# Four layer norms whose input is centred by the weight matrix in front of them, in a five-stage image block

## The diff under test

The centring matrix moves into the weights. The columns of four weight matrices (tokenizer projection, attention output, second feed-forward matrix, holographic output) are centred once over the output features, on VectorE, and two biases once with a one-column matmul. The tokenizer also adds its pooled part through the centring matrix where it used the identity. So what reaches attention n1 and n2, feed-forward n1 and holographic n2 has mean zero over the features. These four norms drop the centring matmul; their square and their product read SBUF where they read PSUM. Attention n3 and holographic n1 keep it.

```diff
+def centre_columns(nc, dve, S, src, dst, small, name):
+
+    halves = src.rearrange("p (m c) -> p m c", m=2)
+    nc.vector.tensor_reduce(small[:, 0:2], halves, AX.X, ALU.add).then_inc(S[name + "_s"], 1)
+    dve.wait_ge(S[name + "_s"], 1)
+    nc.vector.tensor_scalar(small[:, 2:4], small[:, 0:2], 1.0 / C, None, ALU.mult).then_inc(S[name + "_m"], 1)
+    dve.wait_ge(S[name + "_m"], 1)
+    nc.vector.tensor_tensor(dst.rearrange("p (m c) -> p m c", m=2), halves, small[:, 2:4].unsqueeze(2).broadcast_to([P, 2, C]),
+                            ALU.subtract).then_inc(S[name + "_c"], 1)
...
 # tokenizer
+        pe.wait_ge(S["wp_c"], 1)
...
-            mm(ps[:, PROJ, 0:TOK], W("tok_wp"), z[:, p * TOK:(p + 1) * TOK], start=True, stop=False)
-            mm(ps[:, PROJ, 0:TOK], K("ident"), base[:, p * TOK:(p + 1) * TOK], start=False, stop=True).then_inc(S["pj"], 1)
+            mm(ps[:, PROJ, 0:TOK], wpc[:, :], z[:, p * TOK:(p + 1) * TOK], start=True, stop=False)
+            mm(ps[:, PROJ, 0:TOK], K("centre"), base[:, p * TOK:(p + 1) * TOK], start=False, stop=True).then_inc(S["pj"], 1)
...
 # Norm
+    def square_of(self, src, s):
+
+        self.nc.scalar.activation(self.sq[s], src, ACT.Square).then_inc(self.S[self.name + "_sq"], 1)
+
+    def scale_of(self, dve, src, n, s, out):
+        dve.wait_ge(self.S[self.name + "_r"], n + 1)
+        self.nc.vector.tensor_tensor(out, src, self.r[s], ALU.mult).then_inc(self.S[self.name + "_x"], 1)
...
 # attention, TensorE
+        pe.wait_ge(S["wo_c"], 1)
-            if step == 0:
-                pe.wait_ge(S["n3_x"], past(SLOTS * i + s - (SLOTS - 1)))
-                n1.centre(h(i, s), s)
...
-                mm(area(ps, s, 3), W("at_wo"), ao[s], start=True, stop=True).then_inc(S["wo"], 1)
-            if step == 14:
-                pe.wait_ge(S["o1"], SLOTS * i + s + 1)
-                n2.centre(o1[s], s)
+                mm(area(ps, s, 3), woc[:, :], ao[s], start=True, stop=True).then_inc(S["wo"], 1)
...
 # attention, ScalarE
             if step == 0:
-                n1.square(act, SLOTS * i + s, s)
+                act.wait_ge(S["n3_x"], past(SLOTS * i + s - (SLOTS - 1))).then_inc(S["held"], 1)
+                n1.square_of(h(i, s), s)
...
             if step == 14:
-                n2.square(act, SLOTS * i + s, s)
+                act.wait_ge(S["o1"], SLOTS * i + s + 1)
+                n2.square_of(o1[s], s)
...
 # attention, VectorE: scale -> scale_of(h) at step 2, scale_of(o1) at step 15
...
 # routed feed-forward, TensorE
+        mm(ps[:, 0, 0:1], K("centre"), W("ff_b2"), start=True, stop=True).then_inc(S["b2p"], 1)
+        pe.wait_ge(S["b2c"], 1)
+        pe.wait_ge(S["w2_c"], 1)
...
             if step == 9:
-                pe.wait_ge(S["o"], SLOTS * i + s + 1)
-                n1.centre(o[s], s)
-            if step == 9:
                 n1.variance(pe, SLOTS * i + s, s)
...
 # holographic, TensorE (the bias the same way as above)
-            if step == 14:
-                pe.wait_ge(S["o"], SLOTS * i + s + 1)
-                n2.centre(o[s], s)
+                mm(area(ps, s, 3), woc[:, :], nb[s], start=True, stop=True).then_inc(S["wo"], 1)
...
 # holographic, ScalarE
+        act.wait_ge(S["boc"], 1)
...
             if step == 14:
-                n2.square(act, SLOTS * i + s, s)
+                act.wait_ge(S["o"], SLOTS * i + s + 1)
+                n2.square_of(o[s], s)
```

More of the change, by code:

```diff
@@ L238, in tokenizer @@
     wqs = sb("tok_wqs", P)
+    wpc, wp_small = sb("tok_wpc", P), sb("tok_wp_small", 4)
     wks, wvs = kq[:, 0:P], kq[:, P:2 * P]
@@ L251, in tokenizer @@
     shared = nc.dram_tensor("tok_shared", (2, P, CH), F32, kind="Internal").ap()
-    names = ("prep_dve prep_pe prep_act prep2_pe prep2_act half quarter eighth pooled sq mean mean2 varq low0 var rstd qc qcs qsq qv qr qn qq qs base "
+    names = ("wp_s wp_m wp_c prep_dve prep_pe prep_act prep2_pe prep2_act half quarter eighth pooled sq mean mean2 varq low0 var rstd qc qcs qsq qv qr qn qq qs base "
              "kx kq scored s1 top shifted exp den rden er share vx zmul zadd zred pj tok free")
@@ L678, in _ @@
         V.tensor_scalar(wqs[:, :], W("tok_wq"), lnq16, None, ALU.mult).then_inc(S["prep_dve"], 1)
+        centre_columns(nc, dve, S, W("tok_wp"), wpc[:, :], wp_small, "wp")
         def key(m, s, c):
@@ L861, in attention @@
              + Norm.names("n1", "n2", "n3") +
-             " tn kv qsq qv qm qr qn ksq kss ksm kr kn v kpvp kpt vp sc mx sh ex den rden w wt wts ao aos wo o1 hb o3")
+             " held wo_s wo_m wo_c tn kv qsq qv qm qr qn ksq kss ksm kr kn v kpvp kpt vp sc mx sh ex den rden w wt wts ao aos wo o1 hb o3")
     def sb(name, cols):
@@ L875, in attention @@
     ao, o1, hb, o3 = sb("ao", UT), sb("o1", UT), sb("hb", UT), sb("o3", UT)
+    woc = ctx.enter_context(nc.sbuf_tensor("at_woc", [P, P], F32))
+    wo_small = ctx.enter_context(nc.sbuf_tensor("at_wo_small", [P, 4], F32))
     sp_ = ctx.enter_context(nc.sbuf_tensor("at_softplus", [P, 8], F32))
@@ L1007, in stage @@
             if step == 7:
-                act.wait_ge(S["o3"], past(SLOTS * i + s - (SLOTS - 1)))
+                act.wait_ge(S["o3"], past(SLOTS * i + s - (SLOTS - 1))).then_inc(S["held"], 1)
                 A(hb[s], h(i, s), ACT.Identity, bias=W("L0_attn_b2")).then_inc(S["hb"], 1)
@@ L1033, in _ @@
         V = nc.vector
+        centre_columns(nc, dve, S, W("at_wo"), woc[:, :], wo_small, "wo")
         x = W("L0_attn_scale")
@@ L1046, in stage @@
             if step == 2:
-                n1.scale(dve, SLOTS * i + s, s, xn[s])
+                n1.scale_of(dve, h(i, s), SLOTS * i + s, s, xn[s])
             if step == 4:
@@ L1083, in stage @@
             if step == 15:
-                n2.scale(dve, SLOTS * i + s, s, xn[s])
+                n2.scale_of(dve, o1[s], SLOTS * i + s, s, xn[s])
             if step == 16:
@@ L1099, in routed_ffn @@
     STEPS, BEHIND = 13, 6
-    S = Sems(nc, ctx, "ff", Norm.names("n1") + " hs wb wbs dg wc gt eq cnt f fr ft fts " + " ".join(f"hid{s} g{s}" for s in range(SLOTS)) + " y yf o")
+    S = Sems(nc, ctx, "ff", Norm.names("n1") + " w2_s w2_m w2_c b2p b2c hs wb wbs dg wc gt eq cnt f fr ft fts " + " ".join(f"hid{s} g{s}" for s in range(SLOTS)) + " y yf o")
     def sb(name, cols):
@@ L1109, in routed_ffn @@
     g = sb("g", 2 * MH * UT)
+    w2c = ctx.enter_context(nc.sbuf_tensor("ff_w2c", [P, P], F32))
+    w2_small = ctx.enter_context(nc.sbuf_tensor("ff_w2_small", [P, 4], F32))
+    b2c = ctx.enter_context(nc.sbuf_tensor("ff_b2c", [P, 1], F32))
     junk = ctx.enter_context(nc.sbuf_tensor("ff_junk", [P, NT, TOK], BF16))
@@ L1156, in stage @@
                         k = 2 * half + img
-                        m = mm(area(ps, s, 3)[64 * img:64 * img + 64, :], W("ff_w2")[:, 64 * half:64 * half + 64], g[s][:, UT * k:UT * k + UT],
+                        m = mm(area(ps, s, 3)[64 * img:64 * img + 64, :], w2c[:, 64 * half:64 * half + 64], g[s][:, UT * k:UT * k + UT],
                                start=(half == 0), stop=(half == MH - 1))
                 m.then_inc(S["y"], 1)
-            if step == 9:
-                pe.wait_ge(S["o"], SLOTS * i + s + 1)
-                n1.centre(o[s], s)
             if step == 9:
@@ L1174, in stage @@
                 n = SLOTS * i + s
-                act.wait_ge(S["n1_c"], past(n - (SLOTS - 1)))
+                act.wait_ge(S["n1_sq"], past(n - (SLOTS - 1)))
                 act.wait_ge(S["o"], past(n - (SLOTS - 1)))
@@ L1189, in stage @@
             if step == 9:
-                n1.square(act, SLOTS * i + s, s)
+                act.wait_ge(S["o"], SLOTS * i + s + 1)
+                n1.square_of(o[s], s)
             if step == 9:
@@ L1198, in _ @@
         V = nc.vector
+        centre_columns(nc, dve, S, W("ff_w2"), w2c[:, :], w2_small, "w2")
+        dve.wait_ge(S["b2p"], 1)
+        V.tensor_copy(b2c[:, :], ps[:, 0, 0:1]).then_inc(S["b2c"], 1)
+        dve.wait_ge(S["b2c"], 1)
         def stage(step, i, s):
@@ L1236, in stage @@
                 dve.wait_ge(S["fts"], n + 1)
-                V.scalar_tensor_tensor(yf[s], area(ps, s, 3), W("ff_b2"), fts[s], ALU.add, ALU.mult).then_inc(S["yf"], 1)
+                V.scalar_tensor_tensor(yf[s], area(ps, s, 3), b2c[:, :], fts[s], ALU.add, ALU.mult).then_inc(S["yf"], 1)
                 dve.wait_ge(S["yf"], n + 1)
@@ L1240, in stage @@
             if step == 11:
-                n1.scale(dve, SLOTS * i + s, s, h(i, s))
+                n1.scale_of(dve, o[s], SLOTS * i + s, s, h(i, s))
         rounds(dve, STEPS, BEHIND, stage)
@@ L1253, in holographic @@
     S = Sems(nc, ctx, "ho", Norm.names("n1", "n2") +
-             " pr0 pr1 pr2 pr3 pr4 pr5 pr6 pr7 pr8 sn0 sn1 wg gb silu0 silu1 silu2 silu3 hs a1 a2 vps g1 g1s vt vts tk uk kf tq uq qf sa sb sas sbs"
+             " wo_s wo_m wo_c bop boc pr0 pr1 pr2 pr3 pr4 pr5 pr6 pr7 pr8 sn0 sn1 wg gb silu0 silu1 silu2 silu3 hs a1 a2 vps g1 g1s vt vts tk uk kf tq uq qf sa sb sas sbs"
```

(21 more changed lines are left out.)

## What the kernel has to compute

```python
h = tok_ref(x, ...)                                  # 4x4 patches -> 256 tokens: pooled + attention @ proj_w.T + proj_b
h = _layernorm(h + attn_ref(h, ...))
h = _layernorm(h + ffn_ref(h, ...))
h = _layernorm(h + holographic_ref(h, ...))
h = _layernorm(h + experts_ref(h, ...))

# attn_ref
tn = _layernorm(tokens, g1, b1)                      # n1 of the kernel's attention
Q, K, V = tn @ W_q.T, tn @ W_k.T, tn @ W_v.T         # Q and K are then scaled to length 1
# K and V of each block of 128 tokens are projected to 64; softmax over all of them
out = tokens + attn @ W_o.T * 0.1
return _layernorm(out, g2, b2)                       # n2; the norm outside is n3

# ffn_ref: the upper half of the tokens by a router go through
y = (gelu(sel @ w1 + b1) @ w2 + b2) * w_sel          # the norm outside is n1 of the feed-forward

# holographic_ref: phases, running sums, gates, a norm (n1), then
return x + normed @ Wo + bo                          # the norm outside is n2 of this stage
```

## Baseline

| | before |
|---|---|
| measured time (median of 3) | 2374.76 us |
| profiled execution: its own time | 2376.47 us |
| span in the trace | 2374.7 us |
| mean granted TensorE clock | 0.936 |
| PE (TensorE matmul) busy | 2014.5 us, 85% |
| DVE (VectorE) busy | 1707.7 us, 72% |
| ACT (ScalarE) busy | 1385.4 us, 58% |
| POOL (GpSimd) busy | 634.7 us, 27% |

### Its profile

How to read it: one execution, slowest core, us unless ns; L and a number is a source line. 1 busy time by engine, 2 the same in 40 slices (tenths; PEclk the granted TensorE clock), 3 DMA queues, 4 the chain that set the end, 5 groups by cost and what they waited for, 6 DMA issues and landing times. The chain is left out here.

```text
span 2374.7 us, 40518 instructions
## 1 busy us (share of the span) xinstructions
PE 2014.5 (85%) x12862; PEld 974.4 (41%) x12862; DVE 1707.7 (72%) x3753; ACT 1385.4 (58%) x2587; POOL 634.7 (27%) x759
## 2 busy tenths in 40 slices
PE   6998888888988888887776778877699999999997
PEld 2333333333335555654444555555322222232222
DVE  2897877877884565557998575576567777777775
ACT  4665545545636777766776656665445555555553
POOL 5997877877950000000000100100000000000000
PEclk9999989999997899988999789987799999999999
DMA  5787866876850000000000100000000000000000
GB/s 197 228 230 212 217 196 195 226 208 191 231 139 1 1 0 0 0 0 1 0 0 0 27 1 0 0 0 0 0 1 5 10 5 9 4 9 4 9 5 14
DMA packets 77256, 152.98 MB, mean 64 GB/s; under 512 B 25680, under 2 KB 27728, under 8 KB 72784
## 3 DMA queue, kind: packets, MB, share of 16 engines
q1 hardware_dynamic: 77136, 151.30, 22.5%
HBM read 138.69 MB, written 12.58 MB: 64 GB/s over the span
## 5 line engine op out<-in xcount | busy, mean ns | idle before, releaser
L1928 DVE SCALAR_TENSOR_TENSOR mo_hid<-psum,mo_nb,mo_gbs 128x1024 f32<-128x1024 f32 x256 | 328.1, 1282 | 138.2 <-ACT mo_gbs L1797 97.1
L1797 ACT ACTIVATE mo_gbs<-psum 128x1024 f32<-128x1024 f32 x256 | 261.1, 1020 | 226.4 <-PE psum L1700 226.4
L257 PE MATMUL psum<-tok_x,tok_wkc 64*64 64x256 f32 x2048 | 284.3, 397 | 60.6 <-DVE tok_zp L704 45.8
L257 PE MATMUL psum<-tok_x,tok_wvc 64*64 64x256 f32 x2048 | 283.5, 397 | 3.8 <-DVE tok_zp L704 3.7
L1715 PE MATMUL psum<-mo_hid,mo_w2c 128*64 128x512 f32 x1024 | 276.6, 618 | 7.4 <-DVE mo_hid L1928 5.3
L1449 POOL TENSOR_TENSOR ho_mr<-ho_vps,ho_tab 128x256 f32<-128x256 f32 x32 | 23.3, 728 | 924.9 <-ACT ho_vps L1398 924.8
L1709 PE MATMUL psum<-mo_hs,mo_stage 64*128 64x512 f32 x1024 | 264.1, 594 | 0.3 <-DVE mo_dsel L1983 0.3
L257 PEld LDWEIGHTS psum<-tok_x,tok_wkc 64*64 64x64 f32 x2048 | 129.7, 135 | 273.0 <-issue 233.2
L689 DVE TENSOR_TENSOR tok_kq<-psum,tok_qs 128x512 f32<-128x512 f32 x256 | 174.6, 682 | 87.6 <-PE psum L257 87.4
L381 POOL TENSOR_TENSOR tok_zh<-tok_zp 128x256 f32<-128x256 f32 x256 | 199.0, 778 | 20.8 <-DVE tok_zp L704 20.5
L1855 POOL TENSOR_TENSOR mo_ya<-mo_ya,weights_sb 128x512 f32<-128x512 f32 x16 | 20.6, 1285 | 638.1 <-DVE mo_ya L1943 638.1
(11 more groups left out here) (299 smaller groups left out, 4323.3 us busy)
## 6 DMA issues: line engine op xcount, KB each, us to landing
tok_wide<-tok_shared SPq DMA_DIRECT2D x256, 256.0 KB, 6.8
tok_x<-x SPq DMA_DIRECT2D x32, 1024.0 KB, 8.2
tok_x<-x SPq DMA_DIRECT2D x64, 512.0 KB, 5.4
tok_shared<-tok_share SPq DMA_DIRECT2D x32, 256.0 KB, 4.2
out<-mo_yb SPq DMA_DIRECT2D x64, 64.0 KB, 1.6
weights_sb<-weights_in SPq DMA_DIRECT2D x1, 1789.0 KB, 8.9
consts_sb<-consts SPq DMA_DIRECT2D x1, 1042.0 KB, 5.1
mo_stage<-experts_up SPq DMA_DIRECT2D x2, 512.0 KB, 6.5
```

The lines of the kernel that those rows point to most:

```text
L257: return nc.tensor.matmul(out, lhsT, rhs, start=start, stop=stop, **kw)
L1797: A(images(gbs[e % 2]), ps[:, GB:GB + 2, :], ACT.Copy).then_inc(S["gbs"], 1)
L1928: V.scalar_tensor_tensor(images(hid[e % 2]), ps[:, at:at + 2, :], nb1[:, e:e + 1], images(gbs[e % 2]), ALU.max, ALU.mult)\
```

## Timing with the edit

Change in run time: +1.0%.

The changed kernel is slower: 2399.68 us (median of 4; 2396.06 to 2406.27) against 2375.47 us for the kernel before in the same comparison (2374.66 to 2376.87). The ratio is 1.0104, with a 95% interval of 1.0080 to 1.0129. The profiled execution took 2397.66 us, its span is 2395.9 us, and its mean granted TensorE clock is 0.912 where it was 0.936.

The account below looks back on a forecast made before the run. It took attention as bound by turns by TensorE and engine round trips, feed-forward by VectorE, the holographic stage by TensorE. Gains of 17 + 12 + 2 less 3 us preparation made 28 us: 2347 us, range 2322 to 2366.

Parts of the forecast that it names:

- VectorE keeps all its work: 2 us: Routed feed-forward: VectorE, busy 149.6 of 160 us, keeps its work, so only 2 us of a 17 us ceiling is gained.
- half of a ceiling of 33 us: Attention: 64 matmuls of 0.52 us give at most 33 us; partly off the path, so 17 us gained.
- Holographic stage: 12 us of gain: Holographic stage: ScalarE waits 48.8 us for centring matmuls, so matmul and hop are mostly exposed; 12 us of 17 gained.
- Preparation: about 3 us: Ahead of four phases: new small vector instructions and one-column matmuls cost about 3 us in all.
- The other side: Whole kernel: ScalarE and VectorE set the pace; preparation and lower clock cost 6 us: 2381 us; slower by over 0.2%: 0.04.

## Looking back

### Why the prediction was wrong

It said 28 us faster, 2347 us, with 2322 to 2366 us as the range; the kernel became 24 us slower, 2399.68 us.

**The main cause.** In the routed feed-forward the removed centring matmul had filled the time in which TensorE waits for ScalarE's squares. Without it TensorE is idle there, and the granted clock falls to 1.2 GHz for about half of each round (0.71 on average in the stage, 0.96 before). The matmuls that follow take nearly twice as long (2.09, 2.04 and 3.68 us for 1.14, 1.10 and 1.95 us), and VectorE, which had set the pace, waits for them: 28.5 us in a stretch of 180 us where it had waited 3.9. The stage went from 224.7 to 261.6 us. The kernel lost less than these 37 us because the holographic stage is 9 us shorter in the same traces, and the tokenizer, whose amount of work is unchanged, happened to be 9 us shorter too. Shown by the runs: with the matmul run again at its old place and its result read by nobody, all else as changed, the stage took 227.6 us at a clock of 0.95 and the kernel 2374.45 us, as fast as before. With only this stage put back the kernel took 2375.21 us, and with only this stage changed 2412.86 us. In the trace of that last kernel, rounds in which the clock came back before the later matmuls took 13.7 us, and rounds in which it stayed low up to 16.5 us, with the same instructions. The Trainium skill, in TensorE: Matmul & The Clock Gate, section "What's actually happening", puts it as "the default state is throttled, and activity releases the throttle". The run with the unread matmul agrees: work that does nothing else took the clock of the stage from 0.71 to 0.95. In this stage that work had to stand in the idle stretch: the same matmul put three steps earlier left the clock at 0.71 and the kernel at 2419.79 us. The Trainium skill, in the same page's section "A second HAM failure mode: psum-queue depth-cycling", tells of short idle times between groups of matmuls that let the clock swing between its two levels. The slices of this stage show such a swing, between 0.50 and 0.93, behind waits of 0.87 and 1.39 us.

**Feed-forward: "VectorE keeps all its work: 2 us" of gain.** This is the step that failed, with 37 us of loss in its place. It took VectorE, busy 149.6 of 160 us, for a reason why a less busy TensorE could not cost anything. It did because the margin of TensorE was at full clock only: when the clock stays at half of it, TensorE's chain no longer fits into a round. The pieces that were missing are the two waits of 0.47 and 0.93 us around which the centring matmuls lay, and that the time between the two squares is set by ScalarE, so most of a removed matmul could only become idle time: the averaging matmuls start 2.06 us apart before and 2.09 us after.

**Attention: half of a ceiling of 33 us, 17 us of gain.** Wrong too: 371.9 us before and 374.8 after in the two traces. Two further kernels with attention as before the change and as changed give 374.1 and 374.5 us, so no gain, and no loss that is beyond doubt. The prediction had seen that some of these matmuls lay in a wait of TensorE for ScalarE, and called them free. Removing them had a price. With all removed matmuls run and unread, attention took 368.2 us at a granted clock of 0.93; without them 373.9 to 375.0 us at 0.86 or 0.87 in four traces. That one trace is also 3.7 and 5.9 us shorter than the two of attention as before the change, but their clock was 0.90, so how much of this comes from shorter dependencies and how much from the clock stays open.

**Holographic stage: 12 us of gain.** Right in direction in the traces, and somewhat too large: 399.4 to 390.7 us, and 390.7 to 392.4 us in all four traces of kernels with it changed and without the matmul, against 399.4 and 400.0 us with it as before. The granted clock stayed (0.85 before, 0.84 to 0.87 after). With the unread matmul it took 396.1 us in one trace, so here the matmul itself was worth about 4 us, and the rest came with the dependency. That the size came near is in part luck. It rested on a wait of 48.8 us of ScalarE for the centring matmuls of both norms, read in a stretch that ends at 1600 us; in the whole stage that wait is 75.8 us, and 61.9 us of it remain after the change, before the norm that keeps its matmul. Nor does the gain show in the whole time: with only the feed-forward put back the kernel took 2375.21 us against 2375.09 for the one before. In its trace attention (2.6 us) and the feed-forward (3.4 us) are longer than before, one trace each.

**Preparation: about 3 us.** Small as said, as far as the traces show: the three instructions that centre a weight matrix on VectorE take 0.29, 0.17 and 0.29 us in the holographic stage, and the first instruction of the old preparation starts there 2.2 us after the stage before it, against 1.4 us before the change.

**The other side.** The prediction named a lower granted clock on a less busy TensorE, as the strongest way to a slower kernel, but priced it at 6 us together with the preparation, looked for it in attention where the clock was 0.91, and gave all slower outcomes 0.04. In the feed-forward, whose clock was 0.98, it did not look, and the whole loss came from there.

### What to carry to other kernels

Before a matmul is taken out, look at what TensorE does in the microseconds around it: if it stands next to waits and the engine that it waits for sets their length, its removal mainly makes the idle time longer, and the chain behind may run at half the clock, as it did in this feed-forward. Price that risk by doubling the matmuls that follow and asking whether the round of the engine that sets the pace still holds them; here 4.2 us of matmuls became 7.8 us in a round of 13.45 us, and rounds grew to between 15.0 and 16.5 us. To tell the clock from the dependency, keep the matmul at its place and let nobody read it.

### What the runs showed of the hardware that was not expected

- Removing work from TensorE made a stage 37 us longer, of 225 us, with the same work left on VectorE.
- Where the work stands counts and not only how much there is. The same extra matmul brought the stage to 227.6 us at a clock of 0.95 in one place, and to 280.4 us at 0.71 three steps earlier.
- The waits after which the clock fell are short, 0.87 and 1.39 us with 0.70 us of matmul between them. With waits of 0.47 and 0.93 us and the centring matmuls beside them, and a wait of 1.37 us a little later, it had held in 13 of 15 rounds.
- The clock can also fall and come back early: in four rounds of the kernel with only the feed-forward changed it was low for the averaging matmul and the group behind it (2.09 us) and back for the next (1.10 us), and such a round took 13.7 us, only 0.3 us more than before.
- ScalarE took 0.41 us for a square read from SBUF and 0.38 us for the same square read from PSUM, so that instruction is a little longer in the changed kernel.
